# Second attention core: a step's 16 value products as one run or as two runs of eight

## The chip, the cores and the metric

The kernel runs on one core of a Trainium2 chip. The metric is the device time of one execution in microseconds, taken as the median of several runs. Engines are named as in the profile: PE is TensorE's matmuls, PEld its weight loads, DVE VectorE, ACT ScalarE, POOL GpSimd, SP SyncE.

## What is computed

A small language model's tower of two layers, on 4 sequences of 512 tokens with 256 features: an embedding lookup, causal attention, a mixture of 8 experts, a second attention without a mask but with a bias by relative position, and a last block of three layers with weights of plus or minus one. The change is in the second attention, whose reference is, cut to what matters:

```python
qkv = (x @ Wqkv + bqkv).reshape(B, S, 3, 16, 16)          # 16 heads of 16
scores = jnp.einsum('bhqd,bhkd->bhqk', q, k) * scale
scores = scores + rel_pos_bias[rel][None, None]
probs = jax.nn.softmax(scores, axis=-1)
out = jnp.einsum('bhqk,bhkd->bhqd', probs, v)
return out.reshape(B, S, D_MODEL) @ Wout + bout
```

## The kernel before

Every stage of the tower begins with a barrier of all engines. The stage in question, `attention_stage` (the second core, tiles named attn_core in the profile), computes scores, softmax and value products. Its work is cut into 256 **units** (`UNITS`): one unit is one head and one tile of 128 queries against all 512 keys. Four units, the same query tile in four heads, make a **step** (64 of them); four steps, the four query tiles, make a **group** (16 of them). `n` counts units.

A unit goes through the engines in this way:

- PE, `score(n)`, L1029: one matmul, 128 queries by 512 keys in bf16 (96 rows of contraction), into one of three PSUM banks `ps_s`.
- DVE, `lower(n)`, L1129: adds the bias, writes `neg` (four slots) and each row's minimum.
- ACT, `exponential(n)`, L1085: the exponential into `prob` (four slots).
- PE, `turn(n)`, L1038: four transposes of 128 by 128 into one of three banks `ps_t`.
- `copy_out(n)`: copies `ps_t` into `prob_t`, by ACT (L1093) for even units and by DVE (L1138) for odd ones. `prob_t` has two buffers, one for each of two steps.
- PE, `mix(step)`, L1051: the 16 value products of a step, four key tiles times four heads, each 128 rows of contraction by 32 columns of values, so that four of them stand side by side in the array, at columns 0, 32, 64 and 96. They add up in the bank `ps_o`. The profile shows each as two passes, so a step has 32.

When a group's four steps are mixed, ACT empties `ps_o` (`leave_psum`, L1100), PE turns the result back (`turn_back`, L1061), ACT copies it into rows (`heads_in_rows`, L1105) and DVE inverts the sums (`invert_sums`, L1143).

Nothing schedules this: each engine runs its loop over `n` in the order written, and semaphores release it. On PE the loop is `turn(n)`, `score(n + 4)`, then `mix` of the step before at the last unit of a step (`n % 4 == 3`), and `turn_back` at `n % 16 == 6`. On ACT it is `exponential(n)`, at even `n` `copy_out(n - 2)`, and at `n % 16 == 5` `leave_psum`. Two waits on ACT depend on `mix`:

```python
                    if n >= 8:
                        act.wait_ge(mixed, count(n // 4 - 1))
...
                    act.wait_ge(mixed, count(TPS * group + TPS))
```

The first stands in `copy_out`, the second in `leave_psum`. `mixed` is raised by one when the last product of a step is done. The wait in `copy_out` says that the copies of step s need the mix of step s - 2.

Of the kernel before, what the change touches and what calls it, by code (L numbers as in the profile page):

```python
# [17 lines left out]
P = 128  # L18
# [3 lines left out]
TPS = SEQ // P  # L22
# [33 lines left out]
def count(n):  # L56


    return n + 1
# [891 lines left out]
def attention_stage(nc, name, ident, neg_bias, stacks, v_rows, output):  # L951
# [3 lines left out]
    width = [SEQ for tile in range(TPS)]  # L955
    QUAD = HEADS // 4
    GROUPS = SEQS * QUAD
    UNITS = GROUPS * TPS * 4
# [3 lines left out]
    with st:  # L962
# [4 lines left out]
        prob_t = st.sb("prob_t", [P, 2, 4, SEQ], F32)  # L967
# [9 lines left out]
        act_copied = st.sem("act_copied")  # L977
        dve_copied = st.sem("dve_copied")
        turned = st.sem("turned")
        exped = st.sem("exped")  # L980
        mixed = st.sem("mixed")
        o_left = st.sem("o_left")
# [4 lines left out]
        def unit(n):  # L987

            return n // (16 * QUAD), n // 16 % QUAD, n // 4 % TPS, n % 4

        def copied(n):

            return dve_copied if n % 2 else act_copied

        st.begin()
        with nc.Block() as block:
            @block.sync
            def _(sp):
                stacks.wait_stored(sp, 1)
                stacks.load(sp, 1)  # L1000
                output.load(sp)
                for m in range(2 * D // P):
                    stacks.store(sp, SEQS - 1, m)
                for b in range(2, SEQS):

                    stacks.wait_stored(sp, b)
                    sp.wait_ge(scored, count(TPS * HEADS * (b - 1)))
                    stacks.load(sp, b)
# [11 lines left out]
            @block.tensor  # L1020
            def _(pe):
                def score(n):
                    b, g, i, j = unit(n)
                    h = 4 * g + j
                    if n % (16 * QUAD) == 0:
                        stacks.wait(pe, b)
                    if n >= BANKS:
                        pe.wait_ge(lowered, count(n - BANKS + 1))
                    nc.tensor.matmul(ps_s[n % BANKS][:, 0:width[i]], q[b % 2][:, h, i * P:(i + 1) * P],  # L1029
                                     k[b % 2][:, h, 0:width[i]], start=True, stop=True).then_inc(scored, 1)  # L1030

                def turn(n):
                    i, slot = unit(n)[2], n % SLOTS
                    pe.wait_ge(exped, count(n + 1))
                    if n >= BANKS:
                        pe.wait_ge(copied(n - BANKS), count((n - BANKS) // 2 + 1))
                    for kt in range(width[i] // P):
                        last = nc.tensor.transpose(ps_t[n % BANKS][:, kt * P:(kt + 1) * P],  # L1038
                                                   prob[:, slot, kt * P:(kt + 1) * P], ident[:])
                    last.then_inc(turned, 1)  # L1040

                def mix(step):
                    b, g, i, _ = unit(4 * step)
                    pe.wait_ge(act_copied, count(2 * step + 2))
                    pe.wait_ge(dve_copied, count(2 * step + 2))
                    if i == 0 and step:
                        pe.wait_ge(o_left, count(step // TPS))
                    tiles = width[i] // P
                    for kt in range(tiles):
                        for j in range(4):  # L1050
                            last = nc.tensor.matmul(  # L1051
                                ps_o[32 * j:32 * j + 32, i * P:(i + 1) * P], v_rows[:, TPS * b + kt, 4 * g + j, :],
                                prob_t[:, step % 2, j, kt * P:(kt + 1) * P], start=kt == 0, stop=kt == tiles - 1)
                    last.then_inc(mixed, 1)

                def turn_back(group):
                    pe.wait_ge(o_left, count(group + 1))
                    if group:
                        pe.wait_ge(o_out, count(group))
                    for i in range(TPS):  # L1060
                        last = nc.tensor.transpose(ps_back[:, i].rearrange("p j d -> p (j d)"),  # L1061
                                                   o_rows[:, i * P:(i + 1) * P], ident[:])
                    last.then_inc(o_turned, 1)

                for n in range(LEAD):
                    score(n)
                for n in range(UNITS):
                    turn(n)
                    if n + LEAD < UNITS:
                        score(n + LEAD)  # L1070
                    if n % 4 == 3 and n >= 4:
                        mix(n // 4 - 1)
                    if n % 16 == 6 and n >= 16:
                        turn_back(n // 16 - 1)
                mix(UNITS // 4 - 1)
                turn_back(GROUPS - 1)

            @block.scalar
# [1013 lines left out]
```

## Time and profile before

| | |
|---|---|
| median of 3 runs | 1297.64 us (1297.38 to 1299.66) |
| the profiled execution | 1299.36 us |
| its span | 1297.6 us |
| its mean granted TensorE clock | 0.926 of full speed |
| the second core, first to last record of its matmuls | 829.8 to 1083.7 us for L1029 and L1051 (a turn back of 0.66 us follows at 1084.7) |
| busy share of the whole span | PE 78%, DVE 53%, ACT 45%, POOL 17% |

The span is the profiled time from the first to the last instruction; 1.8 us of the execution lie outside it. The shares are averages over stages with different limits, so they say little of one stage. The page's chain that ended last reaches back only into the last block, since a barrier begins each stage. What the second core is limited by is read from its own stretch of the timeline: which instruction follows which on PE, at what distance, and who was idle until then. Ends of matmuls are modelled, so distances between starts are the safer reading.

### The profile page before, as it was taken

How to read it: one execution, taken by the hardware profiler on the slowest of the kernel's cores; microseconds unless marked ns; L12 is line 12 of the kernel's file. 1: busy time of each engine (PE TensorE's matmuls, PEld its weight loads, DVE VectorE, ACT ScalarE, POOL GpSimd, SP SyncE). 2: the span in 40 equal slices, each digit the busy share in tenths (PEclk: the TensorE clock that was granted, in tenths of full speed). 3: DMA queues.
4: the chain of work that ended last, by engine and by line, in shares of the span. 5: the costliest groups of instructions: out<-in, count | busy, mean ns of one | idle time of the engine just before them, and what ended most of it. 6: DMA issues, size and time to landing. Idle time of an engine off the chain costs nothing. (4 is left out here: it accounts for less than half of the span.)

```text
span 1297.6 us, 24160 instructions
## 1 busy us (share of the span) xinstructions
PE 1008.1 (78%) x8166; PEld 746.4 (58%) x8167; DVE 681.8 (53%) x1929; ACT 589.6 (45%) x1114; POOL 218.8 (17%) x321
## 2 busy tenths in 40 slices
PE   0004838888756099999999829599999998599998
PEld 0003703333346099999999728377777777354554
DVE  2448657777375611111111068599999994723432
ACT  2445315665511033232323234599999994312221
POOL 5002005433312022222222111030000000200000
PEclk9999958999985589999999959799999999799999
DMA  9980974410092255555455238734040002000000
GB/s 347 427 344 31 291 202 119 113 51 2 2 292 66 73 184 171 193 172 192 170 194 169 93 127 269 216 113 99 3 99 2 3 3 58 1 1 16 16 17 17
DMA packets 79854, 160.74 MB, mean 124 GB/s; under 512 B 18957, under 2 KB 59477, under 8 KB 76437
## 3 DMA queue, kind: packets, MB, share of 16 engines
q1 hardware_dynamic: 75252, 147.27, 34.7%
q0 software_dynamic: 4512, 12.33, 2.8%
q8 instruction: 50, 0.82, 0.3%
q14 instruction: 40, 0.32, 0.1%
HBM read 124.90 MB, written 34.47 MB: 123 GB/s over the span
## 5 line engine op out<-in xcount | busy, mean ns | idle before, releaser
L1756 ACT ACTIVATE experts_h_t<-experts_ps_h,b1c 128x128 f32<-128x128 f32 x312 | 88.9, 368 | 228.7 <-PE experts_ps_h L1708 228.7
L1129 DVE CUSTOM_DVE_ANT_0 attn_core_neg<-attn_core_ps_s,neg_rel 128x512 f32<-128x512 f32 x256 | 168.8, 681 | 13.9 <-PE attn_core_ps_s L1029 12.1
L1085 ACT ACTIVATE attn_core_prob<-attn_core_neg,attn_core_row_min 128x512 f32<-128x512 f32 x256 | 173.7, 716 | 5.2 <-DVE attn_core_row_min L1129 5.1
L1038 PE MATMUL attn_core_ps_t<-ident,attn_core_prob 128*128 128x128 f32 x1024 | 159.6, 279 | 0.6 <-ACT attn_core_prob L1085 0.4
L1708 PEld LDWEIGHTS experts_ps_h<-experts_x_t,feed_w_of 128*128 128x128 f32 x1248 | 147.5, 195 | 2.5 <-issue 0.6
L1708 PE MATMUL experts_ps_h<-experts_x_t,feed_w_of 128*128 128x128 f32 x1248 | 147.8, 278 | 0.3 <-DVE experts_x_t L1776 0.3
L1719 PE MATMUL experts_ps_y<-w_all,experts_h_t 128*128 x624 | 141.0, 380 | 0.0
L1038 PEld LDWEIGHTS attn_core_ps_t<-ident,attn_core_prob 128*128 128x128 f32 x1024 | 119.0, 142 | 35.7 <-ACT attn_core_prob L1085 24.8
L921 DVE CUSTOM_DVE_ANT_0 attn_core_junk<-attn_core_ps_s,neg_causal 128x384 bf16<-128x384 f32 (+3 forms) x256 | 113.7, 485 | 42.4 <-PE attn_core_ps_s L796 41.2
L1719 PEld LDWEIGHTS experts_ps_y<-w_all,experts_h_t 128*128 128x128 f32 x624 | 115.9, 191 | 13.9
L877 ACT ACTIVATE attn_core_prob_t<-attn_core_ps_t 128x1024 f32<-128x1024 f32 (+1 forms) x96 | 83.9, 878 | 67.9 <-PE attn_core_ps_t L820 66.8
L1029 PE MATMUL attn_core_ps_s<-attn_k,attn_q 96*128 96x512 bf16 x256 | 99.0, 388 | 15.4 <-PEq L82 15.4
L1867 PE MATMUL signs_ps_layer<-signs_ga_hi,signs_wb 128*128 128x512 f16 x256 | 97.2, 380 | 0.0
L1867 PE MATMUL signs_ps_layer<-signs_ga_lo,signs_wb 128*128 128x512 f16 x256 | 97.1, 379 | 0.0
L796 PE MATMUL attn_core_ps_s<-attn_k,attn_q 96*128 96x384 bf16 (+3 forms) x256 | 71.3, 326 | 30.1 <-DVE attn_core_mins L936 17.7
L1776 DVE COPY experts_x_t<-experts_ps_x 128x256 f32<-128x256 f32 x39 | 16.5, 425 | 139.1 <-PE experts_ps_x L1696 139.1
L1138 DVE COPY attn_core_prob_t<-attn_core_ps_t 128x512 f32<-128x512 f32 x128 | 87.8, 686 | 1.1 <-PE attn_core_ps_t L1038 1.1
L1783 DVE TENSOR_TENSOR experts_y<-experts_ps_y,b2r 128x256 f32<-128x256 f32 x39 | 16.6, 425 | 123.7 <-PE experts_ps_y L1719 123.7
L1093 ACT ACTIVATE attn_core_prob_t<-attn_core_ps_t 128x512 f32<-128x512 f32 x128 | 75.2, 588 | 7.5 <-PE attn_core_ps_t L1038 7.4
L251 PE MATMUL embed_ps_pmean<-embed_total,embed_ones 128*128 128x1 f32 x2 | 0.6, 349 | 94.7 <-DVE embed_total L222 94.7
L773 POOL TENSOR_SCALAR_AFFINE_SELECT attn_core_prob_t<-attn_core_prob_t 128x256 f32<-128x256 f32 (+1 forms) x96 | 46.3, 482 | 159.6 <-ACT attn_core_prob_t L877 159.3
L1680 POOL DMA_INDIRECT y_rows<-experts_y,scatter_row x39 | 38.5, 987 | 201.4 <-DVE experts_y L1783 201.4
(237 smaller groups left out, 1590.5 us busy)
## 6 DMA issues: line engine op xcount, KB each, us to landing
feed_w_of<-in_L_ffn_w SPq DMA_DIRECT2D x39, 1024.0 KB, 4.7
embed_ring<-in_L_tok_weight SPq DMA_DIRECT2D x16, 2000.0 KB, 14.9
qk_scratch<-attn_qk_parts SPq DMA_DIRECT2D x32, 384.0 KB, 4.4
attn_q<-qk_scratch SPq DMA_DIRECT2D x6, 1536.0 KB, 9.5
attn_k<-qk_scratch SPq DMA_DIRECT2D x6, 1536.0 KB, 16.1
qk_scratch<-attn_qk_parts SPq DMA_DIRECT2D x32, 256.0 KB, 4.4
w_all<-in_L_ffn_w SPq DMA_DIRECT2D x8, 1024.0 KB, 10.7
qk_scratch<-attn_qk_parts SPq DMA_DIRECT2D x32, 128.0 KB, 5.2
```

Source lines behind the costliest of these rows:

```text
L877: nc.scalar.activation(prob_t[:, step % RING, heads[0]:heads[-1] + 1, 0:width].rearrange("p (x y) t -> p x y t", x=2), ps_t[fill % 2][:, : ...
L921: nc.vector.tensor_tensor_reduce(junk[:, n % JUNK, 0:width], scores_of(step, j), neg_causal[:, SEQ - width:], 1.0, BIG, ALU.add, ALU.min, ...
L1029: nc.tensor.matmul(ps_s[n % BANKS][:, 0:width[i]], q[b % 2][:, h, i * P:(i + 1) * P], k[b % 2][:, h, 0:width[i]], start=True, stop=True).t ...
L1038: last = nc.tensor.transpose(ps_t[n % BANKS][:, kt * P:(kt + 1) * P], prob[:, slot, kt * P:(kt + 1) * P], ident[:])
L1085: nc.scalar.activation(prob[:, slot, 0:width[i]], neg[:, slot, 0:width[i]], ACT.Exp, bias=row_min[:, slot:slot + 1], scale=-1.0).then_inc( ...
L1093: nc.scalar.activation(prob_t[:, n // 4 % 2, n % 4, 0:width[i]], ps_t[n % BANKS][:, 0:width[i]], ACT.Copy).then_inc(act_copied, 1)
L1129: nc.vector.tensor_tensor_reduce(neg[:, slot, 0:width[i]], ps_s[n % BANKS][:, 0:width[i]], neg_bias[:, lo:lo + width[i]], 1.0, BIG, ALU.ad ...
L1138: nc.vector.tensor_copy(prob_t[:, n // 4 % 2, n % 4, 0:width[i]], ps_t[n % BANKS][:, 0:width[i]]).then_inc(dve_copied, 1)
L1708: last = nc.tensor.matmul(ps_h[s][half][:, m, :], w1_of[:, s, c, at:at + P], x_t[:, s, c, :], start=c == 0, stop=c == DC - 1)
L1719: last = nc.tensor.matmul(ps_y[s][:], h_t[:, s, m, :], w2[:, bass.ds(e, 1), m, :].rearrange("p a n -> p (a n)"), start=m == 0, stop=m == H ...
L1756: last = nc.scalar.activation(h_t[:, s, m, :], ps_h[s][m // PER_BANK][:, m % PER_BANK, :], ACT.Relu, bias=b1c[:, bass.ds(e * HC + m, 1)])
L1867: last = nc.tensor.matmul(ps[m % 4][:], w[:, k, m * P:(m + 1) * P], src[x][:, k, :], start=k == 0 and x == 0, stop=k == chunks - 1 and x == 1)
```

## The change

On PE, `mix(step)` becomes `mix(step, half)`. Half 0 does the products of key tiles 0 and 1, half 1 those of key tiles 2 and 3, eight each. Half 0 stands where the whole mix stood, behind `score(n + 4)` at the last unit of the next step; half 1 stands one unit later, behind the next `turn` and `score`. Only half 1 raises `mixed`. The waits ahead of a mix are made by half 0 alone. After the loop the last halves follow without anything between.

```diff
-                def mix(step):
+                def mix(step, half):
                     b, g, i, _ = unit(4 * step)
-                    pe.wait_ge(act_copied, count(2 * step + 2))
-                    pe.wait_ge(dve_copied, count(2 * step + 2))
-                    if i == 0 and step:
-                        pe.wait_ge(o_left, count(step // TPS))
-                    tiles = width[i] // P
-                    for kt in range(tiles):
+                    if half == 0:
+                        pe.wait_ge(act_copied, count(2 * step + 2))
+                        pe.wait_ge(dve_copied, count(2 * step + 2))
+                        if i == 0 and step:
+                            pe.wait_ge(o_left, count(step // TPS))
+                    for kt in (2 * half, 2 * half + 1):
                         for j in range(4):
                             last = nc.tensor.matmul(
                                 ps_o[32 * j:32 * j + 32, i * P:(i + 1) * P], v_rows[:, TPS * b + kt, 4 * g + j, :],
-                                prob_t[:, step % 2, j, kt * P:(kt + 1) * P], start=kt == 0, stop=kt == tiles - 1)
-                    last.then_inc(mixed, 1)
+                                prob_t[:, step % 2, j, kt * P:(kt + 1) * P], start=kt == 0, stop=kt == TPS - 1)
+                    if half:
+                        last.then_inc(mixed, 1)
...
                     if n % 4 == 3 and n >= 4:
-                        mix(n // 4 - 1)
+                        mix(n // 4 - 1, 0)
+                    if n % 4 == 0 and n >= 8:
+                        mix(n // 4 - 2, 1)
                     if n % 16 == 6 and n >= 16:
                         turn_back(n // 16 - 1)
-                mix(UNITS // 4 - 1)
+                mix(UNITS // 4 - 2, 1)
+                mix(UNITS // 4 - 1, 0)
+                mix(UNITS // 4 - 1, 1)
                 turn_back(GROUPS - 1)
```

The orders of ACT and DVE are as before. On PE, a plain step of a late group stands like this before, from the score ahead of one mix to the score ahead of the next (ps_s is written by `score`, ps_t by `turn`, ps_o by `mix`; the digit is the bank):

```order
L1029 MATMUL attn1_core_ps_s0<-attn1_k0,attn1_q0 128x512
L1051 MATMUL attn1_core_ps_o<-attn1_core_prob_t,attn1_v_rows 32x128 x16
L1038 MATMUL attn1_core_ps_t0<-ident,attn1_core_prob 128x128 x4
L1029 MATMUL attn1_core_ps_s1<-attn1_k0,attn1_q0 128x512
L1038 MATMUL attn1_core_ps_t1<-ident,attn1_core_prob 128x128 x4
L1029 MATMUL attn1_core_ps_s2<-attn1_k0,attn1_q0 128x512
L1038 MATMUL attn1_core_ps_t2<-ident,attn1_core_prob 128x128 x4
L1029 MATMUL attn1_core_ps_s0<-attn1_k0,attn1_q0 128x512
L1038 MATMUL attn1_core_ps_t0<-ident,attn1_core_prob 128x128 x4
L1029 MATMUL attn1_core_ps_s1<-attn1_k0,attn1_q0 128x512
```
One run of 16 products lies between a score and a turn. In the changed program the same stretch reads (the products' line is the same, L1051):

```order
L1029 MATMUL attn1_core_ps_s0<-attn1_k0,attn1_q0 128x512
L1051 MATMUL attn1_core_ps_o<-attn1_core_prob_t,attn1_v_rows 32x128 x8
L1038 MATMUL attn1_core_ps_t0<-ident,attn1_core_prob 128x128 x4
L1029 MATMUL attn1_core_ps_s1<-attn1_k0,attn1_q0 128x512
L1051 MATMUL attn1_core_ps_o<-attn1_core_prob_t,attn1_v_rows 32x128 x8
L1038 MATMUL attn1_core_ps_t1<-ident,attn1_core_prob 128x128 x4
L1029 MATMUL attn1_core_ps_s2<-attn1_k0,attn1_q0 128x512
L1038 MATMUL attn1_core_ps_t2<-ident,attn1_core_prob 128x128 x4
L1029 MATMUL attn1_core_ps_s0<-attn1_k0,attn1_q0 128x512
L1038 MATMUL attn1_core_ps_t0<-ident,attn1_core_prob 128x128 x4
L1029 MATMUL attn1_core_ps_s1<-attn1_k0,attn1_q0 128x512
L1051 MATMUL attn1_core_ps_o<-attn1_core_prob_t,attn1_v_rows 32x128 x8
```
There are now two runs of eight, with a turn and a score between them, and the second run stands between the score behind the step's first turn and the step's second turn.

The second place is the step in which a group ends, from its last mix to the turn back. Before:

```order
L1051 MATMUL attn1_core_ps_o<-attn1_core_prob_t,attn1_v_rows 32x128 x16
L1038 MATMUL attn1_core_ps_t2<-ident,attn1_core_prob 128x128 x4
L1029 MATMUL attn1_core_ps_s0<-attn1_k0,attn1_q0 128x512
L1038 MATMUL attn1_core_ps_t0<-ident,attn1_core_prob 128x128 x4
L1029 MATMUL attn1_core_ps_s1<-attn1_k0,attn1_q0 128x512
L1038 MATMUL attn1_core_ps_t1<-ident,attn1_core_prob 128x128 x4
L1029 MATMUL attn1_core_ps_s2<-attn1_k0,attn1_q0 128x512
L1061 MATMUL attn1_core_ps_back<-ident,attn1_core_o_rows 128x128 x4
L1038 MATMUL attn1_core_ps_t2<-ident,attn1_core_prob 128x128 x4
```
And changed (L1062 is the turn back's L1061, one line lower):

```order
L1051 MATMUL attn1_core_ps_o<-attn1_core_prob_t,attn1_v_rows 32x128 x8
L1038 MATMUL attn1_core_ps_t2<-ident,attn1_core_prob 128x128 x4
L1029 MATMUL attn1_core_ps_s0<-attn1_k0,attn1_q0 128x512
L1051 MATMUL attn1_core_ps_o<-attn1_core_prob_t,attn1_v_rows 32x128 x8
L1038 MATMUL attn1_core_ps_t0<-ident,attn1_core_prob 128x128 x4
L1029 MATMUL attn1_core_ps_s1<-attn1_k0,attn1_q0 128x512
L1038 MATMUL attn1_core_ps_t1<-ident,attn1_core_prob 128x128 x4
L1029 MATMUL attn1_core_ps_s2<-attn1_k0,attn1_q0 128x512
L1062 MATMUL attn1_core_ps_back<-ident,attn1_core_o_rows 128x128 x4
L1038 MATMUL attn1_core_ps_t2<-ident,attn1_core_prob 128x128 x4
```
The group's last eight products, which ACT's `leave_psum` waits for, have moved from ahead of the step's first turn to behind it and a score; the turn back, which waits for `leave_psum`, still stands behind the third turn and score.

## Rows read from the trace of the kernel before

**Rows 1.** Busy time by stretch: us from:to, length, PE, PEld, DVE, ACT, POOL, then granted clock; and the sum of four stretches.
```profile
964.00:1028.00 64.00, 64.00 (x872) 49.61 (x874) 61.22 (x169) 61.00 (x108) 2.36 (x4) 1.00 0.06 14
...
sum 238.00, PE 238.00 PEld 184.80 DVE 227.52 ACT 226.57 POOL 18.17; mean PE 59.50 PEld 46.20 DVE 56.88 ACT 56.64 POOL 4.54
```
**Rows 2.** Timeline of a plain step: start us, us, engine line op [idle before <-releaser], PE and PEld.
```profile
942.21 0.66 PE L1038 MATMUL attn_core_ps_t<-ident,attn_core_prob 128*128 128x128 f32 x4
...
942.71 0.38 PE L1029 MATMUL attn_core_ps_s<-attn_k,attn_q 96*128 96x512 bf16 x1
...
943.36 0.38 PE L1029 MATMUL attn_core_ps_s<-attn_k,attn_q 96*128 96x512 bf16 x1
...
944.02 0.38 PE L1029 MATMUL attn_core_ps_s<-attn_k,attn_q 96*128 96x512 bf16 x1
944.17 0.44 PEld L1038 LDWEIGHTS attn_core_ps_t<-ident,attn_core_prob 128*128 128x128 f32 x4 [0.15 <-ACT attn_core_prob L1085]
...
944.68 0.38 PE L1029 MATMUL attn_core_ps_s<-attn_k,attn_q 96*128 96x512 bf16 x1
...
944.99 0.81 PEld L1051 LDWEIGHTS attn_core_ps_o<-attn_core_prob_t,attn_v_rows 128*32 128x32 f32 x32 [0.32 <-issue]
944.99 1.08 PE L1051 MATMUL attn_core_ps_o<-attn_core_prob_t,attn_v_rows 128*32 128x128 f32 x32
...
946.00 0.42 PEld L1038 LDWEIGHTS attn_core_ps_t<-ident,attn_core_prob 128*128 128x128 f32 x4 [0.20 <-ACT attn_core_prob L1085]
...
946.49 0.38 PE L1029 MATMUL attn_core_ps_s<-attn_k,attn_q 96*128 96x512 bf16 x1
```
**Rows 3.** What the weight loads of L1051 sat idle for: us in all, times.
```profile
  issue: 19.8, 62
```
**Rows 4.** Timeline in the first attention core: a mix of 8 passes.
```profile
298.41 0.16 PEld L832 LDWEIGHTS attn_core_ps_o<-attn_core_prob_t,attn_v_rows 128*32 128x32 f32 x8 [0.17 <-issue]
298.41 0.43 PE L832 MATMUL attn_core_ps_o<-attn_core_prob_t,attn_v_rows 128*32 128x128 f32 x8
...
298.76 0.14 PEld L806 LDWEIGHTS attn_core_ps_back<-ident,attn_core_mins 128*128 128x128 f32 x1 [0.20 <-DVE attn_core_mins L921]
```
**Rows 5.** Timeline, ACT, from the same plain step into the step that ends a group.
```profile
942.91 0.60 ACT L1093 ACTIVATE attn_core_prob_t<-attn_core_ps_t 128x512 f32<-128x512 f32 x1 [0.26 <-PE attn_core_ps_t L1038]
...
943.40 1.33 ACT L1085 ACTIVATE attn_core_prob<-attn_core_neg,attn_core_row_min 128x512 f32<-128x512 f32 x2
...
946.14 0.60 ACT L1100 ACTIVATE attn_core_o_rows<-attn_core_ps_o 128x512 f32<-128x512 f32 x1 [0.32 <-PE attn_core_ps_o L1051]
...
946.63 0.72 ACT L1085 ACTIVATE attn_core_prob<-attn_core_neg,attn_core_row_min 128x512 f32<-128x512 f32 x1
...
947.24 0.59 ACT L1093 ACTIVATE attn_core_prob_t<-attn_core_ps_t 128x512 f32<-128x512 f32 x1
...
947.72 1.33 ACT L1085 ACTIVATE attn_core_prob<-attn_core_neg,attn_core_row_min 128x512 f32<-128x512 f32 x2
```
**Rows 6.** Timeline, PE and PEld, in the step that ends a group (it begins at 946.00).
```profile
947.15 0.38 PE L1029 MATMUL attn_core_ps_s<-attn_k,attn_q 96*128 96x512 bf16 x1
...
947.40 0.42 PEld L1038 LDWEIGHTS attn_core_ps_t<-ident,attn_core_prob 128*128 128x128 f32 x4 [0.26 <-ACT attn_core_prob L1085]
...
947.89 0.38 PE L1029 MATMUL attn_core_ps_s<-attn_k,attn_q 96*128 96x512 bf16 x1
...
948.49 0.42 PEld L1038 LDWEIGHTS attn_core_ps_t<-ident,attn_core_prob 128*128 128x128 f32 x4
...
948.98 0.38 PE L1029 MATMUL attn_core_ps_s<-attn_k,attn_q 96*128 96x512 bf16 x1
...
950.30 0.42 PEld L1038 LDWEIGHTS attn_core_ps_t<-ident,attn_core_prob 128*128 128x128 f32 x4 [0.20 <-ACT attn_core_prob L1085]
```
**Rows 7.** Waits of DVE for scores, 840 to 1078 us: us in all, times, longest.
```profile
DVE attn_core_neg L1129 <- PE attn_core_ps_s L1029: 8.7, 15, 0.6
```
## The prediction

> **What bounds the kernel now.** The change touches one stage, so I read that stage alone, from busy time by stretch down to the timeline of one step. In busy time all three engines look full: in 64 us of the middle PE is busy for all of it, DVE for 61.22, ACT for 61.00, at a granted clock of 1.00 [rows 1]. That ranks nobody, and PE's ends are modelled. The timeline decides. I follow PE from start to start through one plain step [rows 2]: turn at 942.21, scores at 942.71, 943.36, 944.02 and 944.68, the mix's first weight load at 944.99, the next turn at 946.00. That is 0.50 + 0.65 + 0.66 + 0.66 + 0.31 + 1.01 = 3.79 us. The reader should see that no other engine sets any of these distances. A unit without a mix costs 0.66 from score to score, also where the turn's weight load came 0.15 late because of ACT (944.17): PE was still streaming the score ahead of it. The gap of 0.32 ahead of the mix stands as "issue" in 62 of 62 places [rows 3], so no semaphore is behind it. Meanwhile ACT idles 0.26 for a turn of PE [rows 5] and DVE waits for scores 15 times, 8.7 us in all [rows 7]. So PE is the bound, with no slack that its own order leaves open, and 0.1 us more per step on PE is 64 x 0.1 = 6.4 us of the kernel: a barrier of all engines ends the stage, and nothing behind it takes the time back.
>
> **What a mix costs PE besides its products.** From the score ahead of the mix to the score behind the next turn there are 946.49 - 944.68 = 1.81 us; without a mix it would be 0.66. A mix costs 1.15. It is made of an entry (0.31 from the score's start to the first weight load), the run (1.01 to the next turn's weight load, 0.20 of it a gap behind the mix's last weight load), and 0.49 from there to the next score.
>
> The gap of 0.20 is the point where I had to choose. The profile puts it down to ACT's exponential [rows 2]. But the exponential that the turn at 946.00 needs is the second of the pair at 943.40, over at 944.73 [rows 5], 1.3 us earlier; and the first core shows the same 0.20 behind a mix of 8 passes, there put down to DVE [rows 4]. Equal gaps under different names are a cost of leaving the 32-column products, and I take it as paid once per run. The Trainium skill, TensorEngine Tiling (Array Packing), Key Properties, says that a change of tiling mode drains TensorE. By that rule both gaps are paid at each change, as in my sum; by the profile's label only the entry would be, which is the second rival below. The trace agrees with the rule so far as these two places show it.
>
> **The parts of the change.**
> 1. Work removed or added: none; the same 16 products, in 2 x 8.
> 2. A second run per step. The first core's 8 passes take 0.35 from first weight load to the next instruction's [rows 4], 32 passes take 1.01. Passes being alike, 16 take 0.35 + (1.01 - 0.35) x 8/24 = 0.57. The bounds are these two ends, 0.35 and 1.01; 16 lies between, a third of the way, and I keep 0.05 either way for the range. A half then costs 0.31 + 0.57 + 0.49 - 0.66 = 0.71, two cost 1.42, and a step pays 1.42 - 1.15 = **+0.27**. There are 62 such steps: half 1 stands inside the loop at n = 8, 12, ... 252, while the last halves follow one another without a change and cost nothing extra.
> 3. The moved signal, in a plain step. `mixed` now rises behind the next step's first turn and score, and ACT's copy of that turn waits for it, with two exponentials queued behind it. Counted from that turn's start: score 0.50, half 1 at 0.81, its record of (0.43 + 0.65 x 8/24) = 0.65 ends at 1.46, ACT starts 0.07 later (946.07 to 946.14 for L1100 [rows 2, 5]), at 1.53 in place of 0.70 (942.21 to 942.91). From that copy to the turn of the fourth unit the trace has 942.91 to 943.40 to 944.17, 0.49 + 0.77, so that turn's load comes at 2.79. PE now wants it at 0.50 + 0.31 + 0.57 + 0.50 + 0.66 = 2.54. It is 0.25 late. The trace has this very case in the step that ends a group: wanted with the score at 947.15, come at 947.40, and score to score took 0.74, not 0.66 [rows 6]. So **+0.08**, between 0 (a lateness of 0.15 cost nothing) and 0.25 (all of it).
> 4. The moved signal, in the step behind a group's last mix, 15 times. `leave_psum` now waits until 1.53, where it started at 946.14 - 946.00 = 0.14. Behind it in ACT's queue stands the exponential that the third turn needs: 1.53 + 0.49 + 0.77 = 2.79 for that turn [rows 5, 6]. PE wants it at 0.50 + 0.31 + 0.57 + 0.50 = 1.88, so it is 0.91 late; in such a step before it was 0.25 late. Then 0.49 to the score, 1.09 with the turn back to the next score (947.89 to 948.98), 0.31 and 0.57: the step ends at 5.25, in place of 950.30 - 946.00 = 4.30. That is **+0.95** (switch cost included). The fourth turn's exponential ends at 2.02 + 0.61 + 0.48 + 0.72 = 3.83, while PE asks at 3.28 + 0.60 = 3.88, so it is not late.
> 5. DVE: its copies wait for `mixed` too, but each also waits for a turn that PE issues behind half 1, so the new wait ends first. Its own work is 61.22 of 64 us [rows 1], 3.6 of a step of 3.79, in steps that become 4.1: hidden, with more room than before. POOL and the DMA queues get no new wait.
>
> Sum: (62 - 15) x (0.27 + 0.08) + 15 x 0.95 = 16.5 + 14.3 = **+30.7 us**. On the profiled execution, 1299.36, that is 1330.1; it lay 1.7 above the median of the runs, 1297.64, and for the median I forecast **1328**.
>
> **The rivals.**
> - *Only the second run is paid.* If ACT catches up in the longer step so that neither delay reaches PE: 62 x 0.27 = 16.7, or 1314. For it: ACT has idle time in each step. Against: the wait sits in ACT's order ahead of the exponential that PE needs, so idle time earlier doesn't help.
> - *The exit gap is a wait for ACT, as labelled.* Then the second run costs 0.27 - 0.20 = 0.07: 47 x (0.07 + 0.08) + 15 x 0.75 = 18.3, or 1316. Against: that exponential's end at 944.73.
> - *Faster: a long run on PE is what starves DVE and ACT.* The place is the score behind a mix, where DVE waits up to 0.6 [rows 7]. With half a run ahead of it the score comes 0.44 earlier there. This decides if a run of 16 passes costs less than half of 1.15 in all, so that the second entry is hidden; then DVE's own work is the next limit. Its idle time in four stretches is 238.00 - 227.52 = 10.5 us [rows 1]: 1287 at best. Against it: the 62 equal entries.
> - *No change.* Gaps on PE that already exist would have to hold the new ones: 1298. Against it: 62 entries of one size, whatever ACT and DVE do.
> - *Dearer.* If each lateness counts in full (0.25 in place of 0.08) and runs cost 0.05 more each, 47 x 0.27 + 15 x 0.10 = 14 more, or 1342.
>
> That the change does something else than it says I exclude: the order shows two runs of eight.
>
> **How the numbers follow.** The forecast (its own range 1322 to 1334) gets 0.62, only the second run 0.12, the label 0.04, dearer 0.12, faster 0.06, no change 0.04. The range must hold the first three and a part of the fourth: 1312 to 1337, some 0.83 with half of dearer's chance. A change of 0.2% (2.6 us) is about what a measurement can tell from none. Faster 0.06, same 0.04, slower 0.90.
>
> **What would show it.** In the changed profile: L1051's idle "issue" on 124 or so places in place of 62, each near 0.32; a gap of 0.20 behind each run of 16 passes and a run of 0.57 to the next turn; plain steps of 4.1 to 4.2 us, group ends of 5.2; ACT's copy at even units waiting some 0.8 for the products (L1051) once per step; `leave_psum` waiting over 1 us in place of 0.32. The forecast is wrong if the plain step stays near 3.8, if the gap behind a half shrinks with ACT early, or if the third turn behind a group's end isn't late.

## The result, and the profile after

The changed kernel took 1333.57 us (median of 4 runs, 1332.75 to 1334.32), the kernel before 1298.65 in the same comparison: a ratio of 1.0265 with a 95% interval of 1.0248 to 1.0282, 34.9 us slower. The forecast was 1328, with a range of 1312 to 1337; it was 30.7 us added to a median of 1297.64, and 1.0 of its miss of 5.6 is that this base came out as 1298.65. The profiled execution took 1334.32, its span is 1332.5. The stage's last matmul, the turn back at 1084.70 before, now starts at 1119.57; the stage began 0.8 us later in this execution (first score at 830.6, not 829.8), so it is 34.0 us longer, and what follows it is as long as before (212.9 us).

Busy time by stretch, the columns of [rows 1]:

```profile
964.00:1028.00 64.00, 62.43 (x762) 41.58 (x765) 54.71 (x147) 53.84 (x96) 2.36 (x4) 1.00 0.22 51
```
The granted clock is the same 1.00. PE is no longer busy for all of the stretch, and DVE and ACT have gone from 61 to 54 us: nobody is full. It would be a mistake to read from this that no engine is the bound: the rows below show that PE's order still sets the time, now with waits for ACT in it.

The timeline of a plain step in the changed kernel, PE, PEld and ACT (start us, us, engine line op, idle before and its releaser), answers to [rows 2, 5]:

```profile
948.40 0.42 PEld L1038 LDWEIGHTS attn_core_ps_t<-ident,attn_core_prob 128*128 128x128 f32 x4 [0.20 <-issue]
...
948.89 0.38 PE L1029 MATMUL attn_core_ps_s<-attn_k,attn_q 96*128 96x512 bf16 x1
...
949.20 0.38 PEld L1051 LDWEIGHTS attn_core_ps_o<-attn_core_prob_t,attn_v_rows 128*32 128x32 f32 x16 [0.32 <-issue]
949.21 0.65 PE L1051 MATMUL attn_core_ps_o<-attn_core_prob_t,attn_v_rows 128*32 128x128 f32 x16
...
949.78 0.42 PEld L1038 LDWEIGHTS attn_core_ps_t<-ident,attn_core_prob 128*128 128x128 f32 x4 [0.20 <-ACT attn_core_prob L1090]
...
949.98 0.60 ACT L1098 ACTIVATE attn_core_prob_t<-attn_core_ps_t 128x512 f32<-128x512 f32 x1 [0.41 <-PE attn_core_ps_o L1051]
...
950.27 0.38 PE L1029 MATMUL attn_core_ps_s<-attn_k,attn_q 96*128 96x512 bf16 x1
...
950.47 1.32 ACT L1090 ACTIVATE attn_core_prob<-attn_core_neg,attn_core_row_min 128x512 f32<-128x512 f32 x2
...
950.93 0.38 PE L1029 MATMUL attn_core_ps_s<-attn_k,attn_q 96*128 96x512 bf16 x1
...
951.24 0.42 PEld L1038 LDWEIGHTS attn_core_ps_t<-ident,attn_core_prob 128*128 128x128 f32 x4 [0.32 <-ACT attn_core_prob L1090]
...
951.73 0.38 PE L1029 MATMUL attn_core_ps_s<-attn_k,attn_q 96*128 96x512 bf16 x1
```
Two runs of products show: one starts here at 949.20, 0.31 behind its score at 948.89; its next turn comes at 949.78, 0.58 later, with the gap of 0.20. From score to score there are 1.38 (948.89 to 950.27), then 0.66, then 0.80 (950.93 to 951.73), and the run that closes the step takes 1.38 again: 4.22 for the step, where 4.1 to 4.2 was forecast. Before, the four were 1.82, 0.66, 0.66, 0.66. ACT's copy waits 0.41 for the products of L1051 and starts at 949.98, 1.58 behind its turn. This step follows a group's end; in 30 of the 47 such waits ACT idles 0.68 or 0.69, and some 0.8 was forecast. Two exponentials follow the copy, and the turn at 951.24 is 0.31 late for the first of these. These four distances repeat in the plain steps of the later groups: 0.80 stands 46 times in the stage.

The idle times of L1051's weight loads, and who waited for L1051, answer to [rows 3]:

```profile
  issue: 39.4, 124
...
who waited for it (us, times):
  ACT attn_core_prob_t L1098: 27.8, 47
  ACT attn_core_o_rows L1105: 20.8, 16
```
124 entries in place of 62, all but one of 0.32; and ACT's copies, which had waited for no product, wait 47 times.

The step behind a group's last mix, answering to [rows 5, 6]:

```profile
944.53 0.42 PEld L1038 LDWEIGHTS attn_core_ps_t<-ident,attn_core_prob 128*128 128x128 f32 x4 [0.20 <-issue]
...
944.66 0.60 ACT L1105 ACTIVATE attn_core_o_rows<-attn_core_ps_o 128x512 f32<-128x512 f32 x1 [1.24 <-PE attn_core_ps_o L1051]
...
945.02 0.38 PE L1029 MATMUL attn_core_ps_s<-attn_k,attn_q 96*128 96x512 bf16 x1
...
945.16 0.71 ACT L1090 ACTIVATE attn_core_prob<-attn_core_neg,attn_core_row_min 128x512 f32<-128x512 f32 x1
...
945.92 0.42 PEld L1038 LDWEIGHTS attn_core_ps_t<-ident,attn_core_prob 128*128 128x128 f32 x4 [0.91 <-ACT attn_core_prob L1090]
...
946.42 0.38 PE L1029 MATMUL attn_core_ps_s<-attn_k,attn_q 96*128 96x512 bf16 x1
...
947.52 0.38 PE L1029 MATMUL attn_core_ps_s<-attn_k,attn_q 96*128 96x512 bf16 x1
```
`leave_psum` starts at 944.66 after 1.24 us of idle time; the exponential behind it at 945.16; the turn that needs it loads its weights at 945.92, 0.91 late. From score to score that is 1.40 (945.02 to 946.42) in place of 0.74, and then 1.10 with the turn back, as before.

### The profile page after: what moved, and what is told of

The parts are those of the page before. It is cut to its first block and busy times, and to the rows that moved or that the text cites. A ratio compares the mean times of both kernels' runs of the same rounds, so it can differ in the third digit from the quotient of the medians.

```text
span 1332.5 us, 24160 instructions
## 1 busy us (share of the span) xinstructions
PE 1033.6 (78%) x8166; PEld 735.2 (55%) x8167; DVE 687.2 (52%) x1929; ACT 589.2 (44%) x1114; POOL 219.2 (16%) x321
## 3 DMA queue, kind: packets, MB, share of 16 engines
q1 hardware_dynamic: 75252, 147.27, 33.9%
## 5 line engine op out<-in xcount | busy, mean ns | idle before, releaser
L1038 PE MATMUL attn_core_ps_t<-ident,attn_core_prob 128*128 128x128 f32 x1024 | 165.7, 285 | 8.3 <-ACT attn_core_prob L1090 8.2
L1038 PEld LDWEIGHTS attn_core_ps_t<-ident,attn_core_prob 128*128 128x128 f32 x1024 | 113.0, 142 | 59.8 <-ACT attn_core_prob L1090 32.7
L1051 PE MATMUL attn_core_ps_o<-attn_core_prob_t,attn_v_rows 128*32 128x128 f32 x2048 | 81.9, 279 | 0.0
```

What stands on the lines that cost most here:

```text
L1051: last = nc.tensor.matmul(ps_o[32 * j:32 * j + 32, i * P:(i + 1) * P], v_rows[:, TPS * b + kt, 4 * g + j, :], prob_t[:, step % 2, j, kt * ...
```

## The experiments

Theory: each separate run of value products costs PE 0.28 us beside its products, and the later signal makes ACT late for PE twice, in plain steps and at a group's end. Rivals: the halving itself costs; the runs alone are the whole loss; the signal alone is. The runs before beside them had medians of 1299.12 (the first four experiments) and 1299.14 us (the last four). Each diff is against the changed kernel, except in the third and the last experiment, where it is against the kernel before; what only ends the loop is left out of them. A group's time is the distance from a score to the one 16 units on, in the profiled execution: 15.67 us in the kernel before, 17.89 in the changed one.

**Both halves in the old place.**

```diff
                         mix(n // 4 - 1, 0)
-                    if n % 4 == 0 and n >= 8:
-                        mix(n // 4 - 2, 1)
+                        mix(n // 4 - 1, 1)
...
```

> The two halves follow one another in the place of the old whole mix: no second entry into the 32-column products, no later signal. Theory (each separate run of value products costs PE 0.28 us beside its products, and the later signal stalls ACT): like the kernel before, 1298 us within 2, 62 idle gaps of 0.3 us ahead of L1051. Rival (cutting the mix into eights itself costs, as code or as two accumulations): 1310 or more.

Measured: 1298.78 us, ratio 0.9998 (0.9988 to 1.0007), with 62 entries of "issue", 19.8 us in all, as before. Cutting the mix costs nothing that can be measured; where the halves stand does.

**Second run, signal not moved.**

```diff
-                    if n % 4 == 3 and n >= 4:
+                    if n % 4 == 2 and n >= 4:
                         mix(n // 4 - 1, 0)
-                    if n % 4 == 0 and n >= 8:
-                        mix(n // 4 - 2, 1)
+                    if n % 4 == 3 and n >= 4:
+                        mix(n // 4 - 1, 1)
...
```

> Half 0 one unit earlier, half 1 in the place of the old mix: the second run is paid, but the signal does not move. Theory: 63 x 0.28 = 17.6 us, less some 15 x 0.08 since the group's last run ends earlier for leave_psum: 1315 us; score to score 1.38 twice a step, no third distance above 0.7 in a plain step; ACT's copies wait for no product. Rival (the whole loss is ACT waiting for the later signal): 1298. Rival (the whole loss is the second run): 1333.

Measured: 1316.65 us, ratio 1.0131 (1.0114 to 1.0148), 17.5 over the kernel before. Who waited for L1051 in it:

```profile
who waited for it (us, times):
  ACT attn_core_o_rows L1104: 11.3, 16
```
No copy stands there. A group takes 16.80 us, before 15.67: 1.13 more, four times 0.28. The 0.74 at the group's end stayed, so the small relief there that I had expected did not come: the second half ends where the whole mix ended, and `leave_psum` still starts 0.14 behind the next turn (937.20 against 937.06; before 946.14 against 946.00). The distances in a plain step are as expected. Both rivals that make one cause the whole fall here.

**Signal moved, no second run.**

```diff
-                    if n % 4 == 3 and n >= 4:
-                        mix(n // 4 - 1)
+                    if n % 4 == 0 and n >= 8:
+                        mix(n // 4 - 2)
...
```

> The kernel before with the whole mix of 16 one unit later: one run a step, but the signal moves as in the changed kernel (and by a longer run). Theory: no second run, but the fourth turn of a plain step comes 0.31 us late (+0.14, 47 times) and the third turn behind a group's end 0.91 late (+0.66, 15 times): +16.5 us, 1315 us. Rival (the whole loss is the second run): 1298.

Measured: 1315.00 us, ratio 1.0126 (1.0109 to 1.0143), 15.9 over. Idle time ahead of L1051, and who waited for it:

```profile
  issue: 19.4, 61
...
who waited for it (us, times):
  ACT attn_core_o_rows L1101: 16.6, 16
  ACT attn_core_prob_t L1094: 12.4, 32
```
The entries are 61, one fewer than in the kernel before, but ACT's copies wait for products (32 of these waits stand in the view; in 15 more ACT idles only 0.12 or 0.13), and the distances 0.80 in plain steps and 1.39 at a group's end are those of the changed kernel. A group takes 16.76, that is 1.09 more. Added to the 1.13 of the experiment before it makes 2.22; the changed kernel's group takes 17.89, 2.22 more. The two costs add up.

**Changed kernel without either stall of ACT.**

```diff
-        prob_t = st.sb("prob_t", [P, 2, 4, SEQ], F32)
+        prob_t = st.sb("prob_t", [P, 3, 4, SEQ], F32)
...
-                    if n >= 8:
-                        act.wait_ge(mixed, count(n // 4 - 1))
+                    if n >= 12:
+                        act.wait_ge(mixed, count(n // 4 - 2))
...
-                    if n % 16 == 5 and n >= 16:
+                    if n % 16 == 6 and n >= 16:
                         leave_psum(n // 16 - 1)
```

(`mix` and both `copy_out` take buffer `% 3`, and DVE's wait is changed like ACT's.)

> The changed kernel with three buffers of prob_t in place of two (a copy waits for the mix of three steps before) and leave_psum behind ACT's next exponential and copy: both of ACT's stalls taken away, the second run kept. Theory: 62 x 0.28 = 17.4 us less 15 x 0.08: 1314 to 1316 us; ACT's copies wait for no product, score to score 1.38, 1.38, 0.66, 0.66. Rival (the late turns come from something else than ACT's two waits): 1325 to 1334.

Measured: 1315.29 us, ratio 1.0115 (1.0096 to 1.0134). A plain step's scores, PE:

```profile
940.93 0.38 PE L1029 MATMUL attn_core_ps_s<-attn_k,attn_q 96*128 96x512 bf16 x1
...
942.31 0.38 PE L1029 MATMUL attn_core_ps_s<-attn_k,attn_q 96*128 96x512 bf16 x1
...
942.97 0.38 PE L1029 MATMUL attn_core_ps_s<-attn_k,attn_q 96*128 96x512 bf16 x1
...
943.63 0.38 PE L1029 MATMUL attn_core_ps_s<-attn_k,attn_q 96*128 96x512 bf16 x1
```
1.38, 0.66 and 0.66: the 0.80 is gone, and so is the 1.39 at a group's end; the second run is left. So the late turns came from ACT's two waits. DVE's wait for `mixed` was loosened with them, but in the changed kernel no wait of DVE for products stands in the view of L1051 above.

**Each stall alone.** First three buffers, `leave_psum` where it was (the first two pieces of the diff above alone):

> The changed kernel with three buffers of prob_t, leave_psum where it was: of ACT's two stalls only the one in the copies is taken away. Theory: the late fourth turn of a plain step goes (0.80 to 0.66, 47 times 0.14 = 6.6 us), the group's end keeps its 1.39: 1333.6 - 6.6 = 1327 us. Rival (both stalls are one, at the group's end alone): 1333.

Measured: 1326.04 us, ratio 1.0197 (1.0181 to 1.0213): 7.5 less than the changed kernel's 1333.57. A group takes 17.46, that is 0.43 less, three times 0.14: the distances of 0.80 are gone and the fifteen of 1.39 or 1.40 stay. From first score to last turn back the stage is 7.4 us shorter, 0.6 of it behind the last score.

Then `leave_psum` later, with two buffers (the last piece of that diff alone):

> The changed kernel with leave_psum behind ACT's next exponential and copy, two buffers kept: the stall at the group's end is taken away, or rather moved to one exponential later, where PE has the turn back to do. Theory: third turn in time (1.39 to 0.66), turn back and fourth turn late by 0.1 to 0.2: 15 x 0.6 = 9 us less, 1324 us, between 1322 and 1326. Rival (any later leave_psum delays the turn back by as much): 1331 or more.

Measured: 1324.38 us, ratio 1.0202 (1.0187 to 1.0218): 9.2 less, and 8.4 in the stage of the trace. A group's end in it, ACT and PEld:

```profile
941.38 0.59 ACT L1105 ACTIVATE attn_core_o_rows<-attn_core_ps_o 128x512 f32<-128x512 f32 x1
...
942.03 0.42 PEld L1062 LDWEIGHTS attn_core_ps_back<-ident,attn_core_o_rows 128*128 128x128 f32 x4 [0.19 <-ACT attn_core_o_rows L1105]
...
942.64 0.42 PEld L1038 LDWEIGHTS attn_core_ps_t<-ident,attn_core_prob 128*128 128x128 f32 x4 [0.19 <-ACT attn_core_prob L1090]
```
The stall did move: `leave_psum` at 941.38 now makes the turn back 0.19 late, and the fourth turn's weight load comes 0.19 after the end of the turn back's. The two scores there are 1.29 apart in place of 1.10, but the third turn is in time, 0.66 in place of 1.39. The two savings in the stage, 7.4 and 8.4, fall 2.6 short of the 18.4 of the kernel without either stall: there the copy ahead of `leave_psum` does not wait either, the turn back is in time, and the 1.29 is 1.09.

**The order of ACT's two waits.**

```diff
-                    act.wait_ge(turned, count(n + 1))
                     if n >= 8:
                         act.wait_ge(mixed, count(n // 4 - 1))
+                    act.wait_ge(turned, count(n + 1))
```

> The changed kernel with the two waits of ACT's copy in the other order, mixed first, so that the copy itself holds the wait that ends last, not a wait instruction ahead of it. Theory for the 0.06 us by which the forecast of a plain step was short: copy 0.06 sooner behind the products' end (0.07 in place of 0.13), fourth turn 0.25 late in place of 0.31, score to score 0.74 in place of 0.80: 47 x 0.06 = 2.8 us less, 1330.8 us. Rival (the 0.13 belongs to PSUM or PE, not to the wait): unchanged, 1333.6.

Measured: 1330.42 us, ratio 1.0245 (1.0231 to 1.0259), 3.2 less. Its interval overlaps that of the changed kernel, so the traces have to decide: from first score to last turn back the stage is 286.2 us long in place of 289.0, 2.7 less. A plain step in it:

```profile
950.84 0.64 PE L1051 MATMUL attn_core_ps_o<-attn_core_prob_t,attn_v_rows 128*32 128x128 f32 x16
...
951.55 0.60 ACT L1098 ACTIVATE attn_core_prob_t<-attn_core_ps_t 128x512 f32<-128x512 f32 x1 [0.63 <-PE attn_core_ps_o L1051]
...
952.81 0.42 PEld L1038 LDWEIGHTS attn_core_ps_t<-ident,attn_core_prob 128*128 128x128 f32 x4 [0.26 <-ACT attn_core_prob L1090]
```
The products' record ends at 950.84 + 0.64 = 951.48 and the copy starts at 951.55, 0.07 later; in the changed kernel it was 949.98 against 949.20 + 0.65 = 949.85, 0.13. Both distances hold, to 0.01, in all 47 such copies. The turn's load has 0.26 of idle time ahead of it in place of 0.32, and the score behind it comes after 0.74 or 0.75 in place of 0.80.

**The opposite: two steps' products in one run,** on the kernel before.

```diff
-                    if n % 4 == 3 and n >= 4:
+                    if n % 8 == 3 and n >= 8:
+                        mix(n // 4 - 2)
                         mix(n // 4 - 1)
...
```

(With three buffers of `prob_t` as above.)

> The opposite of the change, on the kernel before: the products of two steps in one run of 32, every other step, with three buffers of prob_t; one run for two steps. Theory: 31 or 32 runs fewer at 0.28 us = 9 us less, 1290 us, as long as DVE, whose idle time in the stage is 10.5 us, keeps up; a pair of steps takes 7.30 in place of 7.58. Rival (the long run starves DVE and ACT, whose scores are three banks deep): 1298 or more, with waits of DVE for scores grown by as much as PE gains.

Measured: 1321.27 us, ratio 1.0165 (1.0151 to 1.0179). My theory for this one fell, its rival holds. PEld, PE, ACT and DVE around a run of 32:

```profile
943.67 0.42 PEld L1038 LDWEIGHTS attn_core_ps_t<-ident,attn_core_prob 128*128 128x128 f32 x4 [0.56 <-ACT attn_core_prob L1087]
...
945.65 0.42 PEld L1038 LDWEIGHTS attn_core_ps_t<-ident,attn_core_prob 128*128 128x128 f32 x4 [0.61 <-ACT attn_core_prob L1087]
...
946.45 1.95 PE L1051 MATMUL attn_core_ps_o<-attn_core_prob_t,attn_v_rows 128*32 128x128 f32 x64
...
949.03 0.60 ACT L1095 ACTIVATE attn_core_prob_t<-attn_core_ps_t 128x512 f32<-128x512 f32 x1 [1.11 <-PE attn_core_ps_t L1038]
...
949.25 0.69 DVE L1131 CUSTOM_DVE_ANT_0 attn_core_neg<-attn_core_ps_s,neg_rel 128x512 f32<-128x512 f32 x1 [1.38 <-PE attn_core_ps_s L1029]
```
The run itself is as cheap as worked out: from score to score 2.69 in place of two times 1.82 less one 0.66, which is 2.98: 0.29 saved. But in its shadow DVE waits 1.38 for the score behind it and ACT 1.11 for the turn, and in the units after a run PE waits for ACT in its turn (0.56 and 0.61 in the first two rows, which follow the run before this one): in a group four distances of 1.03 to 1.14 and one of 0.88 stand where 0.66 stood, some 1.9 more for twice 0.29 saved. A group takes 17.01 in place of 15.67. DVE had 10.5 us of room in 238 [rows 1] and now waits 29.6 us for scores in the stretch in which it waited 8.7 [rows 7]. That more banks of scores would carry it over such a gap was not tried. So a longer run saves entries and starves the others, two runs cost entries; no version tried beats the kernel before.

## Why the prediction held, and the term that it mis-sized

- *PE is the bound, with no slack.* Shown for time added: the second run's cost came out in full, 1.13 a group in the second experiment, PE's waits for late turns too, 1.09 in the third, and both together, 2.22. It does not hold for time taken away: the runs of 32 products saved PE 0.29 each, and DVE and ACT took more than that back.
- *The gap of 0.20 is not a wait for ACT.* Shown: behind the runs of the changed kernel it is still 0.20, under the name "issue" at 944.53 and under ACT's at 949.78 in the rows above. It is also 0.20 behind the runs of 32 products, 64 passes, in the last experiment, at 948.33. The label of the entry is no guide either: with both stalls gone, half of the entries stand under ACT's copy (19.5 us, 61 times), of the same 0.32. The rival that took the label at its word is out. The Trainium skill, TensorEngine Tiling (Array Packing), Key Properties, says that changing the tiling mode drains TensorE. These rows agree with it, as four changes a step are paid where two were; that a drain is what the 0.32 and the 0.20 consist of no run here shows.
- *A second run costs 0.27.* It measured 0.28 (2 x 1.38 - 1.82 - 0.66). A run of 16 passes took 0.57 to 0.58 to the next turn, as interpolated; that passes are alike is borne out by the runs of 64, which take 1.88 where the same line gives 1.89.
- *The moved signal in a plain step, +0.08.* This is the term that was mis-sized: it measured 0.80 - 0.66 = 0.14. I had let ACT start 0.07 behind the products' end, as `leave_psum` does, but the copy started 0.13 behind it. `leave_psum` holds its wait for `mixed` itself; in the copy, the wait for `mixed` is a separate instruction ahead of it (its own record starts at 949.91, the copy's at 949.98), and the experiment with the waits in the other order took the 0.06 away. So the turn came 0.31 late, not 0.25. 47 times 0.06 is 2.8 us.
- *The moved signal at a group's end, +0.95.* The changed kernel's four distances there sum to 1.38 + 1.38 + 1.39 + 1.10 = 5.25; 5.25 was forecast, in place of 4.30.
- *Dearer* was forecast from full lateness and dearer runs; runs were 0.01 dearer, not 0.05, and of a lateness of 0.31 less than half came through.

The sum by measured parts: 62 x 0.28 + 47 x 0.14 + 15 x 0.66 = 17.4 + 6.6 + 9.9 = 33.9, against 34.0 in the stage; the 0.66 is the third turn behind a group's end, 1.40 in place of 0.74. The forecast's 30.7 lacks the 2.8, and 0.6 because the second run measured 0.28 and not 0.27.

*Faster* and *no change* are out, and so is *only the second run is paid*: 17.5 of 34.9 us is what that alone costs, in the second experiment.

## What to carry to other kernels

When an engine's own chain is the bound, cutting a block of work and placing other work between the parts pays its fixed cost of entry and exit once more, and that cost is read from the distances of starts around the block, not from busy time; the cut alone cost nothing here. Before moving the instruction that raises a semaphore, list who waits for it and what is queued behind the waiter: here half of the loss came from a copy and a drain of PSUM on another engine that had hung on the moved signal. A gap of equal size under different releasers' names was a fixed cost here, whatever the name.

## What the hardware showed that I had not expected

An instruction of ACT with two waits started some 0.06 us later when the one that ended last was held by a separate instruction ahead of it: 0.13 against 0.07 behind the same products, 47 times, and 2.7 us of the stage for the order of two lines (3.2 by the medians, 1333.57 to 1330.42).

Lateness is not paid one for one. A turn's weight load that came 0.15 late cost PE 0 [rows 2], 0.25 or 0.26 late cost 0.08, 0.31 late 0.14, and 0.91 late 0.74: in the last three some 0.17 is not paid. That PE is still at work on the score ahead in that time is my reading; no run separates it.
